# Four fused GNN and expert layers: first expert product transposed with w1 streamed per block, and the mask of the counting stage issued later

### What is the reference?

```python
# layer 0: one expert per node; hidden width 1024, relu
hmid = relu(einsum('ecd,edf->ecf', buf, w1) + b1[:, None, :])
ybuf = einsum('ecf,efd->ecd', hmid, w2) + b2[:, None, :]
# layer 1: two experts per node, hidden width 1024, relu
# layers 2 and 3: two experts per node, hidden width 512, gelu
h = gelu(einsum('bsd,dh->bsh', xn, W1[e]) + b1[e], approximate=False)
y_e = einsum('bsh,hd->bsd', h, W2[e]) + b2[e]
y = y + y_e * w_full[..., e, None]
# layer 0's graph step: maximum of the source scores over the edges into a node
m = segment_max(e, edge_dst, num_segments=N)
```

### Which lines change?

Expert blocks: the first product gives its result with the hidden features on the partitions: 128 by 128 pieces of w1 are the stationary operand and the transposed tokens, 128 columns, the moving one. The bias then lies along partitions and goes into ScalarE's activation, 128 columns at a time. w1 and its bias come per block, from a new layout in memory, by a DMA of SyncE into a ring of four slots (1028 KB a block at width 1024, 514 KB at width 512); `route` loads w2 and b2 alone. The copy of the transposed tokens goes from ScalarE to VectorE.

Counting: ScalarE issues the mask of block j-2 after the third strip of block j and not before its first; TensorE reads the ranges of a window at that window.

```diff
 # count_edges, TensorE
-                        of = [ranges_of(e, j, i) for i in range(WPT)]
...
+                            of = ranges_of(e, j, i)
...
 # count_edges, ScalarE
-                        if late(j, 2):
-                            mark(*ago(g, k, 2))
                         strip_free(g, k)
                         for i in range(WPT):
                             e.wait_ge(counted, WPT * j + i + 1)
...
+                            if i == 2 and late(j, 2):
+                                mark(*ago(g, k, 2))
 # experts, SyncE
+                    def body(g):
+                        of = experts_of(e, g)
+                        for s in range(B4):
+                            b = g * B4 + s
+                            if late(b, B4):
+                                e.wait_ge(h_act, FC * (b - B4 + 1))
+                                e.sem_inc(passed, 1)
+                            e.dma_start(w1[:, s, :], inp[f"L{layer}_w1b"][bass.ds(of[s], 1), :, :].rearrange("a p f -> p (a f)")).then_inc(w1_in[s], 16)
 # experts, TensorE
+                    def expand(b, s4, g4):
+                        s = s4 % 2
                         e.wait_ge(xT_made, b + 1)
+                        e.wait_ge(w1_in[s4], 16 * g4 + 16)
...
+                        if late(b, 2):
+                            e.wait_ge(h_act, FC * (b - 1))
+                        for c in range(FC):
                             for h in range(H):
-                                ins = e.matmul(h_ps[f][:, :], xT[:, s, h, :], w1[:, bass.ds(x_, 1), h, f * 512:(f + 1) * 512].rearrange("p a f -> p (a f)"),
+                                ins = e.matmul(h_ps[s][c // 4][:, (c % 4) * 128:(c % 4 + 1) * 128], w1[:, s4, h * F + c * 128:h * F + (c + 1) * 128], xT[:, s, h, :],
                                                start=h == 0, stop=h == H - 1)
-                            ins.then_inc(h_sum, 1)
-
-                    def turn_h(b, s):
...
-                                ins = e.transpose(hT_ps[f][:, i * 128:(i + 1) * 128], hid[:, s, (4 * f + i) * 128:(4 * f + i + 1) * 128], K.ident[:])
-                            ins.then_inc(h_turned, 1)
+                            if c % 4 == 3:
+                                ins.then_inc(h_sum, 1)
 # experts, ScalarE
-                                e.copy(hidT[:, s % 2, 4 * f:4 * f + 4, :].rearrange("p c n -> p (c n)"), hT_ps[f][:, :]).then_inc(hT_copied, 1)
...
+                            for c in range(FC):
+                                if c % 4 == 0:
+                                    e.wait_ge(h_sum, FB * b + c // 4 + 1)
+                                e.activation(hidT[:, s, c, :], h_ps[s][c // 4][:, (c % 4) * 128:(c % 4 + 1) * 128], func,
+                                             bias=w1[:, s4, H * F + c:H * F + c + 1]).then_inc(h_act, 1)
 # experts, VectorE: bias_h and its half of the copies to hidT go away, and
+                            if not (isinstance(g, int) and b + 2 >= NB):
+                                copy_x(b + 2, s % 2)
                             e.wait_ge(y_sum, b + 1)
```

More of the change, by code:

```diff
@@ L749, in unit @@
                                 ins.then_inc(used, 1)
-                            units_of(e, of[i], earlier, unit)
-                            earlier = earlier + of[i][1]
+                            units_of(e, of, earlier, unit)
+                            earlier = earlier + of[1]
                             e.matmul(acc[i % 2][1][:, 0:2], zero[:, 0:P], zero[:, 0:2], start=False, stop=True, skip_group_check=True).then_inc(counted, 1)
@@ L1952, in experts @@
     with Phase(nc, f"ffn{layer}") as outer:
-        w1 = outer.sb("w1", [128, E, H, F])
         w2 = outer.sb("w2", [128, E, FC, D])
@@ L1956, in experts @@
         weights_in = outer.sem("weights_in")
-        bnames = {0: "L0_ffn_b", 1: "L1_ffn_b", 2: "L2_ffn_b", 3: "L3_ffn_b"}[layer]
         def w_load(e):
             for x_ in range(E):
-                e.dma_start(w1[:, x_, :, :], inp[f"L{layer}_w1"][:, x_, :, :]).then_inc(weights_in, 16)
                 e.dma_start(w2[:, x_, :, :], inp[f"L{layer}_w2"][:, x_, :, :]).then_inc(weights_in, 16)
-            e.dma_start(b2[:].rearrange("p e d -> p (e d)"), bcast(inp[bnames + "2"].rearrange("e d -> (e d)"), 128)).then_inc(weights_in, 16)
-        WIN = 16 * (2 * E + 1)
+            e.dma_start(b2[:].rearrange("p e d -> p (e d)"), bcast(inp[f"L{layer}_ffn_b2"].rearrange("e d -> (e d)"), 128)).then_inc(weights_in, 16)
+        WIN = 16 * (E + 1)
         route(K, layer, choices, w_load)
         with Phase(nc, f"blk{layer}") as ph:
-            b1 = ph.sb("b1", [128, E, F])
+            w1 = ph.sb("w1", [128, B4, H * F + FC])
             xg = ph.sb("xg", [128, B4, D])
             xT = ph.sb("xT", [128, 2, H, 128])
-            hid = ph.sb("hid", [128, 2, F])
             hidT = ph.sb("hidT", [128, 2, FC, 128])
@@ L1976, in experts @@
             xT_ps = ph.ps("xT_ps")
-            h_ps = [ph.ps(f"h{i}") for i in range(FB)]
-            hT_ps = [ph.ps(f"hT{i}") for i in range(FB)]
+            h_ps = [[ph.ps(f"h{i}{f}") for f in range(FB)] for i in range(2)]
             y_ps = [ph.ps(f"y{i}") for i in range(2)]
             gathered = [ph.sem(f"gathered{i}") for i in range(B4)]
[L1981 to L1984, removed]
+            w1_in = [ph.sem(f"w1_in{i}") for i in range(B4)]
+            scattered, tick, turned, xT_made, passed = (ph.sem(n) for n in ("scattered", "tick", "turned", "xT_made", "passed"))
+            h_sum, h_act, y_sum, y_biased, y_made, guard = (
+                ph.sem(n) for n in ("h_sum", "h_act", "y_sum", "y_biased", "y_made", "guard"))
             def late(v, n=1):
@@ L1995, in experts_of @@
                 word = e.value_load(K.eblk[0:1, bass.ds(g, 1)], min_val=0, max_val=8 ** (B4 + 1) - 1)
-                return [((word >> (3 * i)) & 7).with_bounds(min_val=0, max_val=E - 1) for i in range(B4 + 1)]
+                return [((word >> (3 * i)) & 7).with_bounds(min_val=0, max_val=E - 1) for i in range(B4)]
             with nc.Block() as block:
@@ L2001, in _ @@
                 def _(e):
-                    e.dma_start(b1[:].rearrange("p e f -> p (e f)"), bcast(inp[bnames + "1"].rearrange("e f -> (e f)"), 128)).then_inc(b1_in, 16)
+                    def body(g):
[6 more added lines that the diff above has]
+                            e.dma_start(w1[:, s, :], inp[f"L{layer}_w1b"][bass.ds(of[s], 1), :, :].rearrange("a p f -> p (a f)")).then_inc(w1_in[s], 16)
+                    loop(e, body)
                 @block.gpsimd
@@ L2036, in turn_x @@
                         ins.then_inc(turned, 1)
-                    def expand(b, s, x_):
+                    def expand(b, s4, g4):
+                        s = s4 % 2
                         e.wait_ge(xT_made, b + 1)
-                        if late(b):
-                            e.wait_ge(h_biased, FB * b)
-                        for f in range(FB):
+                        e.wait_ge(w1_in[s4], 16 * g4 + 16)
+                        if late(b, 2):
+                            e.wait_ge(h_act, FC * (b - 1))
+                        for c in range(FC):
                             for h in range(H):
-                                ins = e.matmul(h_ps[f][:, :], xT[:, s, h, :], w1[:, bass.ds(x_, 1), h, f * 512:(f + 1) * 512].rearrange("p a f -> p (a f)"),
+                                ins = e.matmul(h_ps[s][c // 4][:, (c % 4) * 128:(c % 4 + 1) * 128], w1[:, s4, h * F + c * 128:h * F + (c + 1) * 128], xT[:, s, h, :],
                                                start=h == 0, stop=h == H - 1)
-                            ins.then_inc(h_sum, 1)
-                    def turn_h(b, s):
[L2050 to L2055, removed]
-                                ins = e.transpose(hT_ps[f][:, i * 128:(i + 1) * 128], hid[:, s, (4 * f + i) * 128:(4 * f + i + 1) * 128], K.ident[:])
-                            ins.then_inc(h_turned, 1)
+                            if c % 4 == 3:
+                                ins.then_inc(h_sum, 1)
                     def contract(b, s, x_):
@@ L2061, in contract @@
                             e.wait_ge(y_biased, b - 1)
[L2062 to L2067, removed]
+                        e.wait_ge(h_act, FC * (b + 1))
+                        for c in range(FC):
+                            ins = e.matmul(y_ps[s][:, 0:D], hidT[:, s, c, :], w2[:, bass.ds(x_, 1), c, :].rearrange("p a f -> p (a f)"),
+                                           start=c == 0, stop=c == FC - 1)
                         ins.then_inc(y_sum, 1)
-                    e.wait_ge(weights_in, WIN)
                     turn_x(0, 0, 0)
                     turn_x(1, 1, 0)
-                    expand(0, 0, experts_of(e, 0)[0])
+                    expand(0, 0, 0)
+                    e.wait_ge(weights_in, WIN)
                     def body(g):
@@ L2078, in body @@
                             b = g * B4 + s
-                            more = not (isinstance(g, int) and b + 1 >= NB)
```

(37 more changed lines are left out.)

### Where does the old version spend its time?

How to read it: one execution, slowest core, us unless ns; L and a number is a source line. 1 busy time by engine, 2 the same in 40 slices (tenths; PEclk the granted TensorE clock), 3 DMA queues, 4 the chain that set the end, 5 groups by cost and what they waited for, 6 DMA issues and landing times. The chain is left out here.

```text
span 4387.4 us, 58336 instructions
## 1 busy us (share of the span) xinstructions
PE 3090.5 (70%) x13430; PEld 2198.4 (50%) x13431; DVE 2313.9 (53%) x4716; ACT 978.8 (22%) x1806; POOL 1048.2 (24%) x825
## 2 busy tenths in 40 slices
PE   3555554426677773996599769997883896896796
PEld 2232332225555553664255547775783564595564
DVE  6778888874444445555733343333436444434543
ACT  0022333420111111221132212222341122242121
POOL 0000000028888850221000013332000453000354
PEclk9787777757788885998999779998995998896898
DMA  2222233334444437122355532222774333496233
GB/s 69 106 90 90 97 133 131 120 128 102 102 98 101 100 70 287 34 31 55 131 185 183 206 141 32 34 33 54 258 259 157 64 57 72 150 322 229 55 56 71
DMA packets 331341, 514.61 MB, mean 117 GB/s; under 512 B 55324, under 2 KB 279648, under 8 KB 322240
## 3 DMA queue, kind: packets, MB, share of 16 engines
q1 hardware_dynamic: 241600, 408.03, 26.7%
q0 software_dynamic: 89600, 104.92, 12.6%
HBM read 357.98 MB, written 160.83 MB: 118 GB/s over the span
## 5 line engine op out<-in xcount | busy, mean ns | idle before, releaser
L1300 POOL DMA_INDIRECT att_got<-feat,edges_src_i x400 | 527.5, 1319 | 136.4 <-issue 114.4
L2066 PE MATMUL blk_y<-ffn_w,blk_hidT 128*128 x2304 | 536.9, 383 | 26.4 <-DVE blk_hidT L2153 22.7
L2012 POOL DMA_INDIRECT blk_xg<-xn,gidx x200 | 196.0, 980 | 1493.2 <-SPq L1998 1415.0
L2045 PE MATMUL blk_h<-ffn_w,blk_xT 128*128 x1152 | 537.0, 602 | 0.9 <-issue 0.9
L2066 PEld LDWEIGHTS blk_y<-ffn_w,blk_hidT 128*128 128x128 f32 x2304 | 433.7, 191 | 189.0 <-issue 139.8
L2023 POOL DMA_INDIRECT xres<-blk_y,sidx x200 | 316.9, 1585 | 733.1 <-DVE blk_y L2163 318.3
L1328 PE MATMUL att_ag<-att_msg,att_hot 125*128 125x260 f32 x992 | 334.3, 495 | 167.4 <-DVE att_hot L1435 160.0
L831 DVE CUSTOM_DVE_ANT_0 cnt_junk<-cnt_a_row,cnt_gone 128x3200 bf16<-128x3200 f32 x100 | 347.7, 3483 | 10.3 <-ACT cnt_gone L772 6.2
L2138 DVE TENSOR_TENSOR blk_hid<-blk_h,blk_b 128x512 f32<-128x512 f32 x288 | 196.0, 689 | 288.1 <-PE blk_h L2045 287.9
L1328 PEld LDWEIGHTS att_ag<-att_msg,att_hot 125*128 125x128 f32 x992 | 229.4, 243 | 227.7 <-issue 179.8
L747 PE MATMUL cnt_acc<-cnt_hot_cell,cnt_hot_src 125*128 x1216 | 276.5, 381 | 52.7 <-DVE cnt_hot_cell L854 52.4
(11 more groups left out here) (353 smaller groups left out, 4436.3 us busy)
## 6 DMA issues: line engine op xcount, KB each, us to landing
agg_block<-adj SPq DMA_DIRECT2D x50, 832.0 KB, 4.4
adj<-cnt_strip SPq DMA_DIRECT2D x25, 1600.0 KB, 7.1
adjT<-cnt_counts SPq DMA_DIRECT2D x25, 1600.0 KB, 10.5
agg_block<-adj SPq DMA_DIRECT2D x50, 768.0 KB, 4.2
ffn_w<-in_L_w SPq DMA_DIRECT2D x32, 1024.0 KB, 24.0
agg_block<-adjT SPq DMA_DIRECT2D x25, 832.0 KB, 4.2
agg_feat<-feat SPq DMA_DIRECT2D x150, 128.0 KB, 4.4
agg_block<-adjT SPq DMA_DIRECT2D x25, 768.0 KB, 4.1
```

The costliest lines, as they stand in the source:

```text
L1300: e.indirect_dma_start(got[:, k, i, :], None, K.feat, bass.IndirectOffsetOnAxis(ap=K.src_i[:, t:t + 1], axis=0)).then_inc(gathered[k], 16)
L2012: e.indirect_dma_start(xg[:, b % B4, :], None, K.xn, bass.IndirectOffsetOnAxis(ap=K.gidx[:, b:b + 1], axis=0)).then_inc(gathered[b % B4], 16)
L2045: ins = e.matmul(h_ps[f][:, :], xT[:, s, h, :], w1[:, bass.ds(x_, 1), h, f * 512:(f + 1) * 512].rearrange("p a f -> p (a f)"), start=h == ...
L2066: ins = e.matmul(y_ps[s][:, 0:D], hidT[:, s, c, :], w2[:, bass.ds(x_, 1), c, :].rearrange("p a f -> p (a f)"), start=c == 0, stop=c == FC - 1)
```

### How long did it take before?

| what | value |
|---|---|
| time, median of 3 runs (lowest to highest) | 4388.39 us (4386.37 to 4388.41) |
| the profiled execution's own time, its span | 4389.16 us, 4387.4 us |
| PE busy | 3090.5 us (70%) |
| DVE busy | 2313.9 us (53%) |
| POOL busy | 1048.2 us (24%) |
| ACT busy | 978.8 us (22%) |
| one load of an expert's w1 or w2, width 1024 | 1024.0 KB, 24.0 us to landing, queued behind others |
| scatter of a block (`xres<-blk_y,sidx`), issue to landing | 3.6 / 3.8 / 15.8 us (min, median, max), 200 times |
| PE busy, DVE busy, granted clock, 60 to 1000 us | 458.63 us, 761.75 us, 0.76 |
| the same, 4095 to 4374 us (blocks of layer 3) | 244.78 us, 120.82 us, 0.97 |

### What happened to the run time?

Change in run time: -3.1%.

The kernel after takes 4249.65 us (median of 4, 4241.39 to 4252.18), against 4387.38 us for the kernel before on the same chip (4383.29 to 4388.41): ratio 0.9687, 95% interval 0.967 to 0.9704, 138 us less. The forecast was 4258 us.

What follows compares the result with a forecast made beforehand. TensorE was taken to bound the width-1024 loops, chained scatters the width-512 loops, and ScalarE's wait ahead of the mask to hold up counting. 49 + 43 + 60 - 17 - 5 = 130 us less gave 4258 us, between 4190 and 4325.

Steps and rivals of the forecast that it cites:

- 128-column float32 passes at the pace of transposes: Expert blocks' first product, width 1024: 32 passes of 128 columns at 0.11 us each, 3.5 us, about the 3.60 of before.
- The strongest other way: First product: 128-column passes cost 0.23 us, adding 2.8 us to 88 blocks, some 1 to 112; 4686 us; slower given 0.06.
- Layer 1, 49 us: Layer 1's loop, TensorE-bound: dropping eight transposes back saves 0.87 us in each of 56 blocks, 49 us less.
- Layer 0, 43 us: Layer 0's loop: transposes and TensorE's wait for VectorE's copy to hidT go, 32 x 1.4 = 43 us less.
- Counting, 60 us: Counting: with three strips ahead of the mask TensorE keeps up; 60 of 80 us of VectorE's waits come back.
- the mask itself is hidden behind a window's one-hot tiles: Counting: ScalarE's mask still starts when VectorE's maximum ends, but is covered by one window's one-hots; no separate size.
- The w1 stream in the width-512 loops, 17 us: Width-512 loops: w1 loads share DMA engines with the scatter chain, 0.15 us a block, 112 x 0.15 = 17 us more.
- TensorE's saving doesn't count at width 512: Width-512 loops: scatters form the chain, so TensorE's saving of some 0.4 us a block doesn't reach the end.
- The starts of the four loops, 5 us more: First block of each layer waits for its w1, some 3 us x 4, offset by smaller routing loads; 5 us more.

### Why was the prediction right, and which of its steps missed?

The kernel went from 4387.38 to 4249.65 us; the forecast was 4258 us. There are two main causes of similar size. In counting, ScalarE no longer holds three strips of counts back for a mask that has to wait for VectorE: the mask moved alone gave 51 us in time and 55.4 of the 61.3 us by which counting ends earlier. In the expert loops of width 1024, TensorE, which bounds them, lost its transposes back: the loops are 86 us shorter, 45.9 in layer 0 and 40.3 in layer 1, and useless transposes put back in the same places made them 26.2 and 47.1 us longer again. In layer 1 that is more than the gain, as the new first product is 0.13 us a block slower. Against the two gains stand 28 us which the stream of w1 costs the width-512 loops.

In each point below the forecast's figure comes first and the measured one behind it.

- **128-column float32 passes at the pace of transposes: held nearly.** The forecast took 0.11 us a pass from the transposes of the kernel before, 3.5 us for 32; the passes run at 3.57/32 = 0.112 us. The strongest other way had such passes take as long as 256-column ones, 0.23 us, for a time of 4686 us; the measured pace refutes it. The Trainium skill, "TensorE: Matmul & The Clock Gate", section "LDWEIGHTS (loading the stationary operand)", puts a weight load at its columns divided by 1.2, in ns, from which I estimate 107 ns for 128 columns. The 0.112 us a pass agrees with it if load and pass overlap; which of the two sets the pace it doesn't tell.
- **Layer 1, 49 us: the gain was oversized, 40.3 us.** The term took the 0.87 us of the eight transposes of the hidden tile as the whole difference of a block, as if the new product took no longer than the old one. The product itself had occupied TensorE for 3.44 us from start to start (the 3.60 in the forecast was the row's own length, its modelled end in it), and occupies it for 3.57 us now. Net it is 40.3/55 = 0.73 us a block.
- **Layer 0, 43 us: 45.9 us.** The forecast's own product, 32 x 1.4, is 44.8. It was said that besides the transposes a wait of TensorE for VectorE's copy goes away, 1.4 us a block together; the scatters went from 8.64 to 7.16 us apart. With eight useless transposes a block put back the loop was only 26.2 us longer again: the other 20 us come from the rest of the change. The trace of the kernel before places most of them where TensorE waits for the copy: from the first product's start to the second's it took 4.02 us on average in 28 blocks of layer 0 and 3.44 in a block of layer 1, and the longest gaps stand ahead of the second product:

```profile
1868.42 3.60 PE L2045 MATMUL blk_h<-ffn_w,blk_xT 128*128 x8
1873.38 3.72 PE L2066 MATMUL blk_y<-ffn_w,blk_hidT 128*128 x16 [1.36 <-DVE blk_hidT L2153]
```

The profile puts 13.8 us of idle time in that loop down to the copy, and none after. No run puts the wait back alone.

- **Counting, 60 us: 61.3 us.** The mechanism is as described: from 200 to 880 us ScalarE's waits ahead of the mask went from 341.0 to 19.7 us, and VectorE's waits for TensorE from 78.2 to 2.2 us. That 60 of 80 us would come back was taken without a working, so the close number is in part luck: of the 76 us that these waits lost, 12.6 came back as waits for the mask and 12.3 as time in which the profile names no cause. That the mask itself is hidden behind a window's one-hot tiles was wrong in part: VectorE waits those 12.6 us for it, in ten blocks. And TensorE's reads of the ranges, not counted in the forecast, give 6 of the 61 us, all ahead of VectorE's first maximum: it starts at 248.5 us, at 254.5 with the mask moved alone, and the stretch from there to the last maximum is equally long, 638 us, in both.
- **The w1 stream in the width-512 loops, 17 us: undersized, 28 us.** The charge was 0.15 us a block, without a row to take it from; it is 0.26. The scatters form a chain, each waiting for the landing of the last. With the stream the DMA engines are busy 0.67 of the time in layer 3's loop, a scatter lands after 4.08 us on average, and the scatters are 4.90 us apart; with all but the first four w1 loads of a layer left out it is 0.35, 3.79 and 4.62 us, and 3.80 and 4.63 us in the kernel before. The Trainium skill, "DMA: Bandwidth & Descriptors", section "Queues, rings and completion order", says that each DMA engine takes turns between the queues that have work, a packet at a time; that scatters land later beside the stream agrees with it, though no run here shows the turns themselves.
- **TensorE's saving doesn't count at width 512: held.** Four useless transposes a block changed these two loops by 2.6 and 1.1 us of 270.
- **The starts of the four loops, 5 us more: wrong in sign, 17.8 us less.** The forecast had the first block of each layer wait for its w1, some 3 us. No layer shows that wait: the first product starts 0.48 us after the second pair of transposes in all four. And it didn't see what leaves the same path. Layer 1's first scatter comes 25.4 us after routing ends, 32.7 before. Of these 7.3 us, 3.0 lie ahead of the first transpose, which came 9.3 us after the first gather was issued and comes 6.3 us after it now; the 4 MB broadcast of the first bias is gone there, but w1 loads of as many bytes run in its place, and no run separates the two. The rest lies in the block itself, which no longer passes the bias on VectorE, the transposes and two copies before its second product.

So the total is 8 us from the forecast in part by luck, because its misses offset each other: 9 us too much in layer 1 and 11 too little for the stream, against 3 us too little in layer 0 and 23 for the starts.

### What carries over to other kernels?

Where an engine runs without a hole, what its instructions hold from start to start can be added up, and putting them back shows it; where the loop is a chain of DMAs, the same saving is worth nothing, and traffic added to the same DMA engines makes its links longer, most of all where a large load is issued just behind a link. A long instruction that waits for another engine belongs behind the short ones that others wait for, at the last place in its engine's order where its result still comes in time. A product that yields its result already transposed is a gain if its short passes keep the pace of the long ones: read that pace from any 128-column instruction with its own weight load in the trace.

### What did the runs show of the hardware that was not expected?

Full 128 by 128 weight loads and 128-column float32 passes overlap almost wholly. In 370 us of layer 1's loop of the kernel after both are nearly always busy (PE and PEld busy are the first two numbers behind the window's length; then DVE, ACT, POOL, granted clock, DMA share, GB/s):

```profile
2500.00:2870.00 370.00, 370.00 (x2556) 346.48 (x2555) 58.20 (x155) 116.69 (x408) 129.07 (x100) 1.00 0.64 174
```

At the full granted clock (1.00, the 2.4 GHz level) a pass with its load takes 0.112 us at 128 columns (3.57/32), 0.216 at 256 (16 in 3.46 us) and 0.43 at 512 (8 in 3.44 us, in the kernel before): about 0.84 us per 1000 columns, so that 128 columns need 0.107 us by themselves and nearly nothing of the load is left over.

And a stream that fills the DMA engines can leave one loop's scatters as they are while it stretches another's: with 1028 KB a block the median landing went from 3.8 to 6.4 us in layer 0 and stayed at 3.8 us in layer 1, whose blocks take the same time. The traces show what differs, the place of the load in time. In layer 0 SyncE issues it just behind the scatter, in layer 1 when the scatter has nearly landed:

```profile
1805.04 1.59 POOL L2028 DMA_INDIRECT xres<-blk_y,sidx  x1 [4.44 <-DMA xres<-blk_y,sidx]
1805.46 0.34 SPq L2006 DMA_DIRECT2D blk_w<-in_L_w1b  x1
...
2704.60 1.59 POOL L2028 DMA_INDIRECT xres<-blk_y,sidx  x1 [4.37 <-DVE blk_y L2130]
...
2707.71 0.34 SPq L2006 DMA_DIRECT2D blk_w<-in_L_w1b  x1
```

In 21 blocks of layer 0 in a row the load comes 0.2 to 0.6 us behind the scatter's issue, and the scatter lands after 6.0 to 6.8 us; the last six scatters, with no load behind them, take 3.7 to 3.9. In layer 1 it comes 2.3 to 3.4 us behind, and 49 of 50 such scatters land after 3.7 to 3.9 us. That a load moved in time would move the landing with it is likely from this, but no run moved one.
